# Attention and a quantized feed-forward block on 8 cores: weight tiles in pairs, norms by four, held-back value products

### What does this kernel compute?

```python
xn = layernorm(x)                                   # x: 4 x 4096 x 1024
q, k, v = xn @ Wq.T + bq, xn @ Wk.T + bk, xn @ Wv.T + bv
q, k = rope(q), rope(k)                             # 16 heads of 64
s = softmax(q @ k.T / 8) @ v @ Wo.T + bo
# feed-forward: weights rounded to 4 bits in blocks of 32, activations to 16 bits by their overall maximum
xa   = act_qdq(xn)
up   = act_qdq(xa @ lpbq(w_up).T)                   # 3072 wide
gate = act_qdq(xa @ lpbq(w_gate).T)
gate = act_qdq(gate * fixed_u16(sigmoid(gate)))
o    = act_qdq(gate * up)
y = x + s * silu(o @ lpbq(w_down).T)
```

### What does the change do?

Weight tiles are rounded in pairs: the maxima of two tiles, then one chain of transposes and scales for both, then two roundings; there are two integer tiles and three bfloat16 weight tiles instead of one and two, and a new schedule of the tiles. Squares of four projections are kept, and their norms are done in one group; a projection waits for the norms of the group before it at its group's start only. Exponentials have five buffers instead of three; the value products of a block's first steps stand later and catch up two per step. Sums and denominators have three buffers, and the lags of the reciprocal's round trip are longer. Up products are issued whole, as the gate products were. The position tables now share two buffers and are loaded again for every pair of heads, which makes the room.

```diff
 def task_step(q):
     r = q - NFT
-    return (r // 12 + 1) * 128 + 2 + 10 * (r % 12)
+    u = r % 12
+    return (r // 12 + 1) * 128 + 2 + 42 * (u // 4) + 8 * (u % 4)
+def norm_step(u):
+    return task_step(4 * u + 3) + 8
 def ug_half(j):
-    return ug_step(j) + (0 if j < 96 else 2)
+    return ug_step(j)
+NPB = 5
+NWB = 3
+W_LEAD, W_APART = 18, 15
...
-RC_AT, REC_AT, RR_AT, RB_AT, OB_AT, OS_AT = 24, 28, 31, 35, 39, 42
+RC_AT, REC_AT, RR_AT, RB_AT, OB_AT, OS_AT = 24, 30, 33, 38, 44, 47
+def v_step(n):
+    b, j = divmod(n, 16)
+    return max(n + 1, 16 * b + 3 + j // 2) if b else n + 1
...
-    def sp_tab_load(T):
-        SY.dma_start(TAB[T], tab_d[T]).then_inc(ld_tab[T], 16)
+    def sp_tab_load(g):
+        if g >= 2:
+            SY.wait_ge(p_t2, tasks_to(g - 2))
+            SY.wait_ge(p_t1, tasks_to(g - 2))
+        T = g if g < 8 else (g - 8) % 8
+        SY.dma_start(TAB[g % 2], tab_d[T]).then_inc(ld_tab[g % 2], 16)
     def pe_proj(q, half):
...
-                PE.wait_ge(d_nr, q)
+                PE.wait_ge(a_kb, q)
+                if q % 4 == 0:
+                    PE.wait_ge(d_nr, q // 4)
...
-    def pe_norm(q):
-        PE.wait_ge(p_sq, q + 1)
-        if q >= 1:
-            PE.wait_ge(d_nr, q)
+    def pe_norm(u):
+        PE.wait_ge(p_sq, 4 * u + 4)
+        if 1 <= u < NFT // 4:
+            PE.wait_ge(d_nr, u)
...
     def pe_attn():
-            if n in STEP_UGH and STEP_UGH[n] >= 96:
-                product(STEP_UGH[n], 1)
...
-            if n - 8 in STEP_TASK:
-                pe_norm(STEP_TASK[n - 8])
-            if n >= 18 and (n - 2) % 16 == 0:
-                values(n - 2)
-            if n >= 1 and (n < 16 or (n - 1) % 16 != 0):
-                values(n - 1)
+            if n in STEP_NORM:
+                pe_norm(STEP_NORM[n])
+            for m in VALUES_AT.get(n, ()):
+                values(m)
             if n in STEP_UG:
                 product(STEP_UG[n], 0)
-                if STEP_UG[n] < 96:
-                    product(STEP_UG[n], 1)
+                product(STEP_UG[n], 1)
     def act_attn():
-                if n >= 3:
-                    AC.wait_ge(pe_pv, n - 2)
-                AC.activation(P[n % 3], SC[n % 2], AF.Exp, ...
+                if n >= NPB:
+                    AC.wait_ge(pe_pv, n - NPB + 1)
+                AC.activation(P[n % NPB], SC[n % 2], AF.Exp, ...
     def dv_attn():
-            b, r = divmod(n - 17, 16)
-            if r == 0 and 0 <= b < NBLK:
+            for b in block_at(n, 18):
                 block_out(b)
-            if n - 9 in STEP_TASK:
-                dv_nred(STEP_TASK[n - 9])
+            if n - 2 in STEP_NORM:
+                dv_nred(STEP_NORM[n - 2])
-            for k in w_at(n):
-                dv_w(k)
+            for d in (0, 2):
+                if n - d in STEP_W:
+                    dv_w_max(2 * STEP_W[n - d] + d // 2)
+            if n - 4 in STEP_W:
+                dv_w_scales(STEP_W[n - 4])
+            for d in (6, 8):
+                if n - d in STEP_W:
+                    dv_w_round(2 * STEP_W[n - d] + (d - 6) // 2)
```

More of the change, by code:

```diff
@@ L48, with tasks_to @@
 NTASK = len(TASKS)
+NTAB = 8 + 6 * 8
+def tasks_to(g):
+    return sum(1 for t in TASKS if t[3] <= g)
 def q_tasks_to(p):
@@ L63, in task_step @@
     r = q - NFT
-    return (r // 12 + 1) * 128 + 2 + 10 * (r % 12)
+    u = r % 12
+    return (r // 12 + 1) * 128 + 2 + 42 * (u // 4) + 8 * (u % 4)
 STEP_TASK = dict((task_step(q), q) for q in range(NFT, NTASK))
+def norm_step(u):
+    return task_step(4 * u + 3) + 8
+STEP_NORM = dict((norm_step(u), u) for u in range(NFT // 4, NTASK // 4))
 def ug_step(j):
@@ L98, with wl_step @@
 STEP_PB = dict((pb_step(t), t) for t in range(NP))
[L101 to L118, removed]
-RC_AT, REC_AT, RR_AT, RB_AT, OB_AT, OS_AT = 24, 28, 31, 35, 39, 42
+NPB = 5
+NWB = 3
+W_LEAD, W_APART = 18, 15
+W_ORDER = [0, 1] + [w for _, w in sorted([(ug_step(4 * w), w) for w in range(2, 48)]
+                                         + [(24 + 24 * v, 48 + v) for v in range(24)])]
+WPOS = dict((w, k) for k, w in enumerate(W_ORDER))
+W_PAIR = [0] + [min(ug_step(4 * w) - W_LEAD if w < 48 else NSTEP for w in W_ORDER[2 * m:2 * m + 2])
+                for m in range(1, 36)]
+for m_ in range(34, 0, -1):
+    W_PAIR[m_] = min(W_PAIR[m_], W_PAIR[m_ + 1] - W_APART)
+def wl_step(k):
+    return W_PAIR[k // 2 - 1] + 9 + k % 2 if k >= 4 else 0
+WC = [0, 0]
+for k_ in range(2, 72):
+    w_ = W_ORDER[k_]
+    s_ = W_PAIR[k_ // 2] + 8 + 2 * (k_ % 2)
+    WC.append(max(WC[-1], s_, ug_step(4 * (w_ - NWB) + 3) + 3 if NWB <= w_ < 48 else 0))
+STEP_W = dict((W_PAIR[m], m) for m in range(1, 36))
+STEP_WC = {}
+for k_ in range(2, 72):
+    STEP_WC.setdefault(WC[k_], []).append(k_)
+STEP_WL = {}
+for k_ in range(2, 72):
+    STEP_WL.setdefault(wl_step(k_), []).append(k_)
+RC_AT, REC_AT, RR_AT, RB_AT, OB_AT, OS_AT = 24, 30, 33, 38, 44, 47
 def block_at(n, lag):
@@ L131, in ob_step @@
     return 16 * b + OB_AT
+def v_step(n):
+    b, j = divmod(n, 16)
+    return max(n + 1, 16 * b + 3 + j // 2) if b else n + 1
+VALUES_AT = {}
+for n_ in range(NSTEP):
+    VALUES_AT.setdefault(v_step(n_), []).append(n_)
 def ev_slot(j):
@@ L219, in build_core @@
     QD = [carve(oQD + k * 1024, BF16, 512) for k in range(3)]
-    P = [carve(oP + k * 2048, BF16, 1024) for k in range(3)]
-    TO = [carve(oT + k * 2048, F32, 512) for k in range(2)]
+    P = [carve(oP + k * 2048, BF16, 1024) for k in range(3)] + [carve(oEX + 2048 + k * 2048, BF16, 1024) for k in range(2)]
+    TO = [carve(oT + k * 2048, F32, 512) for k in range(2)] + [carve(oEX + 11264, F32, 512)]
     RB = carve(oRB, F32, 512)
@@ L228, in build_core @@
     WS = [carve(oWS + k * 4096, F32, NC, 128) for k in range(2)]
-    WI = carve(oWI, I8, NC, 128)
-    WB = [carve(oWB + k * 2048, BF16, NC, 128) for k in range(2)]
+    WI = [carve(oWI, I8, NC, 128), carve(oEX + 8192, I8, NC, 128)]
+    WB = [carve(oWB + k * 2048, BF16, NC, 128) for k in range(2)] + [carve(oEX + 6144, BF16, NC, 128)]
     WDO = carve(oWDO, BF16, NC, 128)
[L232 to L237, removed]
+    wm = carve(oEX + 9216, F32, 256)
+    wmt = carve(oEX + 10240, F32, 256)
+    wg8 = carve(oWSM, F32, 64)
+    ws8 = carve(oWSM + 256, F32, 64)
+    wr8 = carve(oWSM + 512, F32, 64)
+    wsf = [carve(oWSM + 768 + k * 512, F32, 128) for k in range(2)]
     X32 = carve(oWSM + 2432, F32, 32)
@@ L240, in build_core @@
     KB = [carve(oKQ + k * 1024, BF16, 512) for k in range(2)]
-    SQB = carve(oKQ + 2048, BF16, 512)
+    SQB = [carve(oKQ + 2048, BF16, 512), carve(oKQ + 4096, BF16, 512)] + [
+        carve(oEX + 13312 + k * 1024, BF16, 512) for k in range(2)]
     T1B = carve(oKQ + 3072, BF16, 512)
-    T2B = carve(oKQ + 4096, BF16, 512)
     QST = carve(oKQ + 5120, BF16, 512)
     KX = [carve(oEX + k * 1024, BF16, 512) for k in range(2)]
-    TAB = [carve(oTAB + k * 2048, BF16, 2, 512) for k in range(2)] + [
-        carve(oEX + 2048 + k * 2048, BF16, 2, 512) for k in range(6)]
+    TAB = [carve(oTAB + k * 2048, BF16, 2, 512) for k in range(2)]
     WKQ = carve(oWKQ, BF16, 2, NC, 128)
@@ L327, in dv_step, with dv_mark @@
         DV.wait_ge(d_small, small[0])
+    def dv_mark(inst):
+        inst.then_inc(d_small, 1)
+        small[0] += 1
+        return small[0]
     def dv_allmax(col, k, out):
@@ L344, in w_src @@
         return wug_d[w] if w < 48 else wdn_d[w - 48]
+    w_seen = {}
     def sp_w_load(k):
@@ L348, in sp_w_load, with dv_w_max @@
             SY.wait_ge(d_wi, k - 1)
-        SY.dma_start(WS[k % 2], w_src(WORD[k][1])).then_inc(ld_ws[k % 2], 16)
-    def dv_w(k):
-        src = WS[k % 2]
+        SY.dma_start(WS[k % 2], w_src(W_ORDER[k])).then_inc(ld_ws[k % 2], 16)
+    def dv_w_max(k):
         DV.wait_ge(ld_ws[k % 2], 16 * (k // 2 + 1))
-        dv_step(DV.tensor_reduce(wm.unsqueeze(2), src.rearrange("p c o -> p o c"), AX.X, ALU.max,
-                                 apply_absolute_value=True))
-        dv_step(DV.transpose(wmt, wm))
[L357 to L360, removed]
-        if k >= 2:
[L362 to L371, removed]
@@ new lines, in dv_w_max, with dv_w_scales @@
+        if k >= 2 and k % 2 == 0:
+            DV.wait_ge(d_wi, k)
+        w_seen[k] = dv_mark(DV.tensor_reduce(wm[:, (k % 2) * 128:(k % 2) * 128 + 128].unsqueeze(2),
+                                             WS[k % 2].rearrange("p c o -> p o c"), AX.X, ALU.max,
+                                             apply_absolute_value=True))
+    def dv_w_scales(m):
+        DV.wait_ge(d_small, w_seen[2 * m + 1])
+        dv_step(DV.transpose(wmt, wm))
+        dv_step(DV.tensor_reduce(wg8.unsqueeze(2), wmt.rearrange("p (g e) -> p g e", e=4), AX.X, ALU.max))
+        if m >= 1:
+            DV.wait_ge(p_w, 2 * m)
+        dv_step(DV.tensor_scalar(ws8, wg8, 1.0 / 7.0, 1e-12, ALU.mult, ALU.max))
+        at = dv_mark(DV.reciprocal(wr8, ws8))
+        for h in range(2):
+            dv_mark(DV.transpose(wsf[h].rearrange("p (g e) -> p g e", e=4),
```

(149 more changed lines are left out.)

54 lines of the change are left out of this document (27 added, 27 removed).

### Where does the old version spend its time?

The page is one execution under the profiler, slowest core; times in us unless marked ns, Lnnn a source line. Parts: engine busy times, 40 slices in busy tenths (PEclk is TensorE's granted clock), DMA queues, the critical chain, the costliest instruction groups (busy, mean ns, idle before and its releaser), DMA issues.

```text
span 2254.6 us, 40552 instructions; the slowest of 8 cores (2228.3 to 2254.6 us)
## 1 busy us (share of the span) xinstructions
PE 1816.0 (81%) x10688; PEld 685.5 (30%) x10688; DVE 1377.8 (61%) x2112; ACT 1373.9 (61%) x1507; POOL 883.7 (39%) x728
## 2 busy tenths in 40 slices
PE   5788688899899977778878888787777766559998
PEld 2344233333333322222222222222222222224443
DVE  6656766666577657766676676655665644524444
ACT  3333387777677766658776877678677667650010
POOL 3665423356675545345444544344444410000000
PEclk9999899999999988889988999899898868879999
DMA  5445345575566685856565665545898899943664
GB/s 145 119 115 142 83 96 122 129 164 118 121 148 151 125 142 131 188 116 169 138 166 149 157 152 151 169 129 129 219 223 197 209 238 209 237 146 89 191 238 159
DMA packets 273981, 350.59 MB, mean 155 GB/s; under 512 B 115168, under 2 KB 192992, under 8 KB 271584
## 3 DMA queue, kind: packets, MB, share of 16 engines
q1 hardware_dynamic: 248624, 336.42, 58.5%
q10 hardware_dynamic: 25136, 11.58, 3.0%
HBM read 198.74 MB, written 136.45 MB: 149 GB/s over the span
## 4 chain that ended last, share of the span: by engine, by line
PE 38%; DVE 20%; DMA 12%; issue 11%; ACT 8%; SPq 5%; POOL 4%; ACTq 1%; DVEq 1%; POOLq 0%
PE JJ L804 10%; PE SC L1228 7%; PE OO L788 7%; ACT arena L880 6%; PE JJ L423 5%; PE SC L765 4%; DMA rc<-arena 3%; DMA arena<-ug_scr 3%; DVE arena L956 3%; DVE arena L354 2%; DMA rr_scr<-rc 2%; DMA arena<-arena 2%; SPq L453 2%; DVE arena L370 2%; PE JJ L1244 1%
## 5 line engine op out<-in xcount | busy, mean ns | idle before, releaser
L880 ACT ACTIVATE arena<-SC,nbias 128x1024 bf16<-128x1024 f32 x1024 | 1084.7, 1122 | 308.6 <-PE SC L767 176.3
L788 PE MATMUL OO<-arena 64*128 64x512 bf16 x4096 | 647.4, 399 | 53.6 <-DVE arena L896 49.1
L765 PE MATMUL SC<-arena 64*128 64x512 bf16 x1024 | 407.3, 400 | 192.7 <-ACT arena L880 179.8
L767 PE MATMUL SC<-arena 64*128 64x512 bf16 x1024 | 412.4, 405 | 0.0
L804 PE MATMUL JJ<-arena 128*128 128x512 bf16 x1536 | 396.1, 392 | 1.1 <-ACT arena L841 1.1
L423 PE MATMUL JJ<-arena 128*128 128x512 bf16 x768 | 220.5, 420 | 110.0 <-DVE nst L500 69.1
L788 PEld LDWEIGHTS OO<-arena 64*128 64x128 bf16 x4096 | 198.4, 98 | 258.0 <-issue 173.8
L765 PEld LDWEIGHTS SC<-arena 64*128 64x128 bf16 x1024 | 97.8, 96 | 528.7 <-issue 489.0
L443 POOL TENSOR_TENSOR arena<-arena 128x512 bf16<-128x512 bf16 x96 | 106.3, 1107 | 357.8 <-ACT arena L435 350.5
L461 POOL TENSOR_TENSOR arena<-arena 128x512 bf16<-128x512 bf16 x96 | 122.2, 1273 | 210.5 <-DMA arena<-arena 199.7
L804 PEld LDWEIGHTS JJ<-arena 128*128 128x128 bf16 x1536 | 128.9, 99 | 238.8 <-issue 130.2
(11 more groups left out here) (107 smaller groups left out, 1970.1 us busy)
## 6 DMA issues: line engine op xcount, KB each, us to landing
ug_scr<-arena SPq DMA_DIRECT2D x192, 256.0 KB, 5.0
arena<-ug_scr SPq DMA_DIRECT2D x96, 512.0 KB, 8.1
t_scr<-arena SPq DMA_DIRECT2D x96, 512.0 KB, 8.9
arena<-wug SPq DMA_DIRECT2D x48, 512.0 KB, 6.2
arena<-t_scr SPq DMA_DIRECT2D x48, 512.0 KB, 8.6
arena<-t_scr SPq DMA_DIRECT2D x16, 1536.0 KB, 7.3
arena<-arena SPq DMA_DIRECT2D x384, 32.0 KB, 2.4
v_scr<-arena SPq DMA_DIRECT2D x64, 192.0 KB, 2.5
```

The lines of the kernel that those rows point to most:

```text
L765: PE.matmul(sc[:, 0:512], kk[0:64, hd, s * 128:(s + 1) * 128], qd[0:64, :], start=True, stop=True, tile_position=(0, 0))
L767: PE.matmul(sc[:, 512:1024], kk[64:128, hd, s * 128:(s + 1) * 128], qd[64:128, :], start=True, stop=True, tile_position=(64, 0)).then_inc( ...
L788: mm = PE.matmul(acc, vt[r:r + 64, ch, 64 * hd:64 * hd + 128], pt[r:r + 64, u * 512:(u + 1) * 512], start=(s == 0 and u == 0), stop=(s == ...
L880: AC.activation(P[n % 3], SC[n % 2], AF.Exp, bias=nbias[:, h % 4:h % 4 + 1], scale=0.125).then_inc(a_exp, 1)
```

### What were the times without the change?

| what | value |
|---|---|
| profiled execution's time, span of its slowest core | 2255.68 us, 2254.6 us |
| spans of the 8 cores | 2228.3 to 2254.6 us |
| TensorE matmul busy | 1816.0 us (81%) |
| VectorE busy | 1377.8 us (61%) |
| ScalarE busy | 1373.9 us (61%) |
| GpSimd busy | 883.7 us (39%) |
| granted TensorE clock, mean of the slowest core | 0.924 |
| DMA moved | 350.59 MB, 155 GB/s |

### What was expected?

Bound: mostly waits between in-order engines, neither TensorE nor ScalarE saturated. 80, about 30 and 15 make 125 us; a third reappears, clock offsets a little, costs added: net about 90 off, 2165 us, between 2090 and 2240.

### Faster or slower?

The kernel now needs 4.1% less time.

The kernel takes 2171.04 us after the change, against 2255.29 us for the kernel before on the same chips: ratio 0.959, 95% interval 0.956 to 0.962, faster by 4.1%. Medians given here can hold disturbed executions, in which one die shows a lower granted clock, so pieces are compared by their ratios to the kernel before, which leave those out (with three exponential buffers, two executions are left). By the ratio the gain is some 92 us, by the medians 84.

The account below looks back on a forecast made before the run.

Parts of the forecast that it names:

- The cause that it named first: TensorE's projections wait 98.9 us for the norms before them; with norms by four, 80 us were taken off.
- two costs to which it gave no figure: 96 up products run whole, 0.97 us more ahead of a score, and position tables streamed again through the sync queue.
- A part reappears as waits for exponentials: Scores already wait 179.8 us for exponentials, ScalarE being the next limit; a third of the 125 us gain should reappear there.
- The clock stays up: A granted clock that stays up offsets a little of the gain lost to waits for exponentials; no size given.
- Block ends lose 30 of their 49.1 us: First value products wait 49.1 us for sums copied out; one step more hold-back, with five exponential buffers, saves about 30.
- The longer lags spare ScalarE 15 us: Wider lags of the reciprocal round trip help ScalarE, which stands behind stores of up to 11.23 us; 15 us.
- Whole up products cost 0.97 us each: Each of 96 whole up products runs 0.97 us more in one piece ahead of a score.
- the way to a slower kernel: Whole up products delay exponentials 93 us in all, norm waits become other waits; near 2310 us; slower by over 2%: 0.08.
- the walk begin at about 200 us: The kernel walks its 1024 attention steps between about 200 and 2040 us.

### Why was the prediction right, and where its steps were not?

The forecast was 2165 us, faster by about 90 us; measured were 2171.04 us, ratio 0.959, so 84 us by the medians and some 92 by the ratio. The cause that it named first is the main cause, but several of its smaller terms were wrong or without a size, and two gains were not seen. That the sum came so near is in part luck. It took 80 us off for the norms, 30 for block ends and 15 for longer lags, gave a third of the 125 back to waits for exponentials, and made the remaining 83 "about 90" with a clock and two costs to which it gave no figure. By that sum the norms alone would have brought some 53 us; they brought 85, and the block ends and the lags brought next to nothing in their waits.

**Main cause: projections no longer wait for the norms.** Before, every projection of keys and queries waited for the norms of the one before it, and those stood in VectorE's order behind weight rounding and gate arithmetic: 69.1 + 29.8 = 98.9 us of TensorE's waits, in 25 waits of up to 11.1 us. VectorE's timeline before shows one (start us, us, instruction, idle before it). The norm product was issued at 849.07 us, and its reduction (L494, L500) came last behind a weight's rounding (L370) and four steps of the gate (L955, L956, L958, L951):

```profile
851.45 1.42 DVE L370 TENSOR_TENSOR arena<-arena 128x1024 int8<-128x1024 f32 x1 [0.17 <-DVE arena L367]
...
854.75 2.97 DVE L956 SCALAR_TENSOR_TENSOR arena<-arena 128x1024 f32<-128x1024 int16 x1
857.82 1.22 DVE L958 TENSOR_REDUCE arena<-arena 128x1 f32<-128x1024 f32 x1
...
859.62 0.16 DVE L494 TENSOR_REDUCE bst<-JJ 128x2 f32<-128x8 f32 x1
859.88 0.85 DVE L500 TENSOR_TENSOR nst<-nst,bst 128x2 f32<-128x2 f32 x1
```

TensorE's next projection waited for it:

```profile
860.87 1.87 PE L423 MATMUL JJ<-arena 128*128 128x512 bf16 x4 [8.64 <-DVE nst L500]
```

The kernel before with norms by four alone took 2179.81 us against 2265.14 us, 85 us less (ratio 0.963; the whole change 0.959), and no wait for norms was left. In the finished kernel with the norms put back for each projection the ratio was 0.983: over half of the gain was gone, and 46.4 us of norm waits were back. So two ways of asking give two sizes, 3.7% alone and 2.4% last out. In both runs the places of the projections moved with the norms; norms for each projection with more steps between them were not tried, so grouping and the longer distance are shown together and not apart. The Trainium skill, "PSUM — Partial Sum Buffer", section "Engine vs sequencer instructions", says that the queues of ScalarE, VectorE and GpSimd are strictly first in, first out. This case's trace agrees: in the rows above the reduction of 0.16 us starts only when the gate's steps ahead of it are through.

Grouping has a price that the forecast did not name: a group's norm products wait for the squares of its last projection, 35.5 us in 8 waits after against 10.3 us in 5 before. The longest:

```profile
1615.90 0.56 PE L548 MATMUL JJ<-one_sb,arena 128*128 128x2 bf16 x16 [15.26 <-POOL arena L502]
```

**A part reappears as waits for exponentials: right.** The forecast put a third of 125 us there, some 42 us. With norms by four alone scores waited 222.2 us for exponentials against 179.8 us before, 42 us more. After the whole change it was 239.4 us, 60 more; but with the up products issued in halves again it was 189.5 us at the same ratio (0.957 against 0.959), so in the finished kernel most of the 60 us goes with the whole up products.

**The clock stays up: right in direction, with no size given, and the size is large.** From 800 to 1000 us the granted clock was 0.85 before and is 0.95 after, with ScalarE at 150 us of 200 instead of 121. Norms by four alone did not do that (0.84 and 123.61 us in that window). Over whole executions (means of the 8 cores) TensorE's matmuls were busy 1805 us before, 1774 with norms by four alone and 1750 after, at granted clocks of 0.929, 0.934 and 0.942; the spans were 2237, 2174 and 2145 us. So of 92 us some 55 are the same matmuls taking less time, and only 37 are less idle time, although 98.9 us of norm waits went. Matmul ends are modelled, so this split is an estimate. The projections on core 6, before and after (busy us, mean ns of one, idle before):

```profile
L423 PE MATMUL JJ<-arena 128*128 128x512 bf16 x768 | 220.5, 420 | 110.0 <-DVE nst L500 69.1 <-DVE nst L498 29.8 <-ACT arena L588 11.1
L482 PE MATMUL JJ<-arena 128*128 128x512 bf16 x768 | 201.1, 391 | 11.2 <-ACT arena L670 11.2
```

**Block ends lose 30 of their 49.1 us: wrong.** The value products at block ends waited 62.4 us after (47.3 us on core 6, whose 49.1 us the forecast used). The step that failed is that one more step of hold-back would be enough for VectorE to have copied the sums. The copy (L976, L977) stands in VectorE's queue behind whatever waits there. VectorE's timeline after, around a block's end:

```profile
1638.28 0.75 DVE L1048 TENSOR_SCALAR arena<-arena,scl 128x1024 int16<-128x1024 f32 x1 [5.86 <-DMA arena<-ug_scr]
...
1642.27 0.68 DVE L976 COPY arena<-OO 128x512 f32<-128x512 f32 x1
1643.05 0.69 DVE L977 TENSOR_TENSOR arena<-OO,arena 128x512 f32<-128x512 f32 x1
```

The copy at 1642.27 has no idle time of its own before it: it stands behind a step of the gate-times-up arithmetic (L1048 to L1053) that waited 5.86 us for its load. TensorE stood from 1635.3 us and waited for it:

```profile
1644.02 1.47 PE L875 MATMUL OO<-arena 64*128 64x512 bf16 x6 [8.74 <-DVE arena L977]
```

What the extra buffers did do was on ScalarE's side: its waits for value products went from 93.3 to 11.0 us. In the finished kernel, three buffers and unheld values put 119.0 us of them back and cost 1.7 points (ratio 0.976).

**The longer lags spare ScalarE 15 us: wrong.** The forecast saw ScalarE stand behind stores of up to 11.23 us on the reciprocal's round trip through DRAM. ScalarE waited 17.7 + 12.8 + 8.6 = 39.1 us for that trip before and 18.8 + 16.8 = 35.6 us after. The step that failed took a longer lag for a shorter stall. Of the two lags that ScalarE stands in, the one from the reciprocal to its store stayed at 3 steps (28 to 31 before, 30 to 33 after), and the one from the store to the load that needs it grew by one step (31 to 35, 33 to 38), and stores as long as before still occur:

```profile
1036.11 11.03 DMA rr_scr<-rc
```

The DMA engines were busier too, with 363.12 MB moved against 350.59 MB and a store of products landing in 10.6 us instead of 8.9. No engine's wait on the slowest core ended on a load of the position tables, which the forecast had added without a figure.

**Whole up products cost 0.97 us each: not in the time.** Named as the way to a slower kernel, at 93 us in all and an end near 2310 us (2256 and 93 make 2349; the difference was not explained). With halves put back the ratio was 0.957 against 0.959; with whole products added to norms by four, 0.965 against 0.963. They moved waits: with halves ScalarE's copies waited 109.6 us for their products instead of 173.6. Why that costs nothing is not shown.

**Weight pairs.** The forecast gave them no term of their own, and they have none: with each tile's chain back at its old place the kernel took 2153.87 us, ratio 0.959. One chain for each tile at the pairs' places did cost 2.5 points (ratio 0.984), so it is where a long chain stands that counts.

**Not seen: the front.** The first exponentials come 20 us sooner, 9 of them with norms by four alone, and none with the norms put back for each projection in the finished kernel: TensorE waited 21.3 us there for GpSimd's squares, one projection at a time, and 8.9 us after. (The forecast had the walk begin at about 200 us; before, its first exponential starts at 273 us on the slowest core.) Some 13 us of the gain are handed back at the first block's end, where VectorE is still rounding the feed-forward's input (L801) and takes the maxima of a pair of weight tiles (L399), and TensorE waits. TensorE's timeline after:

```profile
286.20 1.89 PE L875 MATMUL OO<-arena 64*128 64x512 bf16 x8 [13.37 <-DVE arena L977]
```

and VectorE's, up to the copy that it waited for:

```profile
280.51 0.49 DVE L801 TENSOR_SCALAR arena<-arena,scl 128x1024 bf16<-128x1024 bf16 x1
280.91 3.64 DVE L399 TENSOR_REDUCE arena<-arena 128x128 f32<-128x1024 f32 x2
284.47 0.68 DVE L976 COPY arena<-OO 128x512 f32<-128x512 f32 x1
```

**Not seen: the opening of the gate work.** Steps 320 to 384 went from 140 to 113 us, and norms by four alone did not help there (144). In the finished kernel with weight tiles rounded one by one at their old steps it was 129, with the norms put back for each projection 119, so either left some of that gain. The times go roughly with how long ScalarE's tanh of the gate waits for VectorE between some 790 us and 1000 us: 24.1 us before, 40.9 with norms by four alone, 13.3 after, 24.0 with the weight tiles one by one. What the pairs seem to bring there they lose in steps 384 to 640 (434 us, and 422 with the tiles one by one). Which part carries the rest stays open.

**Open.** The five buffers, undone, cost 1.7 points, while norms by four without them reach 0.963. Some other part of the change therefore costs about as much as the buffers bring. Longer lags, three buffers of sums, held-back values and streamed tables were not taken apart.

### What carries over to other kernels?

A small reduction that gates a large product should not be asked for once per product when it stands in a busy engine's queue: keep the inputs of several, reduce them in one group, and wait once, some steps later. Look at the longest single wait and at what stands ahead of its releaser, rather than at busy shares. Do not book a removed wait as time: by the traces here, 98.9 us of waits went, TensorE's idle time fell by some 37 us, and the rest of the gain was shorter matmuls at a higher granted clock. An experiment that undoes a part inside the finished kernel must put its places back too: here the same weight chains cost 2.5 points at one set of steps and nothing at another.

### What was not expected of the hardware?

The last third of the walk kept its length: steps 720 to 1023 took 446 us before and 452 us after. In most of it the 16 DMA engines were busy 0.86 of the time before and 0.90 after. The windows, core 6 before (1615 to 2014 us) and core 4 after (1547 to 1939 us), roughly steps 760 to 1023, columns as in the windows above:

```profile
1615.00:2014.00 399.00, 269.96 (x1708) 103.31 (x1706) 212.93 (x279) 277.08 (x273) 96.17 (x75) 0.84 0.86 214
```

```profile
1547.00:1939.00 392.00, 255.08 (x1676) 100.33 (x1688) 199.97 (x245) 272.35 (x268) 94.98 (x75) 0.83 0.90 221
```

No engine is above 70% there and the clock stays near 0.84. VectorE's waits in these stretches, before and after:

```profile
DVE rc L901 <- DMA rc<-arena: 73.7, 12, 15.4
DVE arena L967 <- DMA arena<-ug_scr: 56.6, 15, 9.5
```

```profile
DVE arena L1048 <- DMA arena<-ug_scr: 107.0, 28, 8.7
DVE rc L982 <- DMA rc<-arena: 41.7, 9, 10.6
```

About 130 us of VectorE's time went into waiting for transfers before (73.7 + 56.6) and 149 us after (107.0 + 41.7): the waits changed places and the stretch kept its length.
